# A mixture-of-experts kernel: at most two weight pieces of an expert under way, and one wait of the down projection moved by two matmuls

## Chip, core and metric

The kernel runs on one core of a Trainium2 chip. The metric is the device time of one execution, in microseconds (us).
## What is computed

4096 tokens of width 512 first go through a linear layer with a low-rank adapter per batch. The result, called H, goes through a mixture of experts: a router picks 6 of 64 experts for each token, each expert is a gated MLP of hidden width 352, and a shared MLP of width 704 and the input are added. Cut to the part that the change touches:

```python
buf = zeros((E, C, D)).at[se, pos_c].add(where(valid, x[st], 0))  # rows of each expert
g = einsum('ecd,efd->ecf', buf, w_gate)
u = einsum('ecd,efd->ecf', buf, w_up)
eo = einsum('ecf,edf->ecd', silu(g) * u, w_down)
gathered = eo[se, pos_c] * (sw * valid)[:, None]
y = zeros_like(x).at[st].add(gathered)
```

## The kernel before

The first 634 us make H, the routing, the list of tiles and the shared MLP. The rest, some 1760 us, is the expert stage, and the change is in it alone. There an expert's rows are cut into tiles of 128; this run has 223 tiles, three or four for most experts. Every f32 operand of a matmul is split into a high and a low half (`wh`, `wl` for weights, `xgh`, `xgl` for rows, `hh`, `hl` for the hidden values), and a product is three matmuls: high by high, high by low, low by high.

For tile g the engines do this:

- POOL gathers the tile's 128 rows of H into `xg` by an indirect DMA (L904), as soon as PE has transposed the rows that lay in `xg` before. It also adds finished rows to the output by an indirect DMA (L921). Both go through POOL's DMA queue, q0 in the profile.
- PE: `gate_up(g)` is four chunks (k = 0 to 3) of six matmuls into `g_ps` and `u_ps`. At k = 2 it waits for `hl_ready` of the tile before, at k = 3 for the gather of tile g + 1 (`xg_loaded`). Then come the four transposes of the rows of tile g + 1 (`transpose_rows`, L1045, into `xt_ps`), then `down` of tile g - 1 (three chunks of three matmuls into `o_ps`), then three transposes of tile g's hidden values (L1076, into `ht_ps`), then `gate_up(g + 1)`.
- ACT: silu of `g_ps`, the high half of the next rows (`xgh`, L946), the high half of the hidden values (`hh`), and then some of the eight chunks of the next expert's weights: `wh` (L961). Before those it waits until the expert's weights have landed.
- DVE: `hm` = silu times up (L1011), the low half of the next rows `xgl` (L989), two loads of table words into registers (L863), a wait for `d_done`, which PE sets at the end of `down` (L996, whose instruction is the one shown as L873), the scaled output `eo` of tile g - 1 (L1000), then the low half `hl` of the hidden values (L1022, L1023), which PE awaits at k = 2, then the low half of the weight chunks (`wl`, L1006).
- SP: loads an expert's weights, 2.1 MB, in four pieces of 544 KB each (L101, queue q1), into one of two buffers, as soon as DVE has split the expert that lay there (`wl_ready`). In the trace it issues the four pieces half a microsecond apart.

`down` waits at the first matmul of its third chunk (n == 2) for both `hm_ready` and `xgl_ready` of the tile (`wait_turned`): what follows `down` needs them. All orders are written out by hand; no planner moves anything.

Of the kernel before, what the change touches and what calls it, by code (L numbers as in the profile page):

```python
# [4 lines left out]
P = 128  # L5
TOK, D = 4096, 512
BATCH, SEQ = 16, 256
KD = D // P
E, TOPK = 64, 6
# [28 lines left out]
def moe_kernel(nc, xT, xn, WT, AT, BT, scal, idx, gwT, cst, pad, shg, shd, wE, out):  # L38
# [12 lines left out]
    with top:  # L51
# [37 lines left out]
        raw16, wh16, wl16 = (t[:].rearrange("p (n c) -> p n c", c=CH) for t in (w_raw, wh, wl))  # L89
        xg = sb(top, "xg", [P, D])  # L90
        idxc = [sb(top, f"idxc{p}", [P, 1], i32) for p in range(2)]
        w_loaded = [sem(f"w_loaded{p}") for p in range(2)]
        wh_ready, wl_ready = sem("wh_ready"), sem("wl_ready")
        y_stored, added = sem("y_stored"), [sem(f"added{p}") for p in range(2)]
        idx_ready, xg_loaded = sem("idx_ready"), sem("xg_loaded")
# [1 line left out]
        def load_expert(sp, e, par, parts=range(NLD)):  # L97

            for n in parts:
                a = par * WROW + n * LD  # L100
                sp.dma_start(w_raw[:, a:a + LD], wE[e, :, n * LD:(n + 1) * LD]).then_inc(w_loaded[par], 16)  # L101

        def split_mm(out_, lh, ll, rh, rl, first, last):

# [5 lines left out]
        with ExitStack() as ctx:  # L110
# [150 lines left out]
            with nc.Block() as block:  # L261
# [155 lines left out]
                def _(act):  # L417
# [58 lines left out]
                    def group(n, first, last):  # L476
                        for f, (f0, fw) in enumerate(FSC):
                            act.wait_ge(sgu_done, 6 * n + f + 1)

                            if f >= 2 or not first:  # L480
                                act.wait_ge(sm_ready, 6 * n + f - 1)
                            act.activation(sg[f % 2][0:fw, :], sg_ps[f % 2][0:fw, :], ACT.Silu).then_inc(ssilu_done, 1)
                            if f == 0 and not first:

                                act.wait_ge(so_done, 4 * n)
                            act.wait_ge(sm_ready, 6 * n + f + 1)
                            act.copy(smh[0:fw, f, :], sm[f % 2][0:fw, :]).then_inc(smh_ready, 1)
                        if last:

                            act.wait_ge(w_loaded[0], 16 * NLD)  # L490
                            for q in range(NCH):
                                act.copy(wh16[:, q, :], raw16[:, q, :]).then_inc(wh_ready, 1)
                        else:
                            columns_hi(n + 1, False)
# [354 lines left out]
        with ExitStack() as ctx:  # L849
# [26 lines left out]
            with nc.Block() as block:  # L876
                @block.sync
                def _(sp):
                    load_expert(sp, 1, 1, [3])
                    with sp.Fori(1, E // 2) as i:  # L880
                        for par in range(2):

                            sp.wait_ge(wl_ready, NCH * (2 * i + par - 1))
                            hold(sp, "sp")
                            load_expert(sp, 2 * i + par, par)
                    for par in range(2):
                        sp.wait_ge(w_loaded[par], 16 * NLD * (E // 2))

                    sp.sem_inc(w_loaded[0], 16 * NLD)

                @block.gpsimd
                def _(pool):
# [47 lines left out]
                @block.scalar  # L940
                def _(act):
                    total = tiles(act)

                    def rows_hi(g):
                        act.wait_ge(tx_done, g + 1)
                        act.copy(xgh[:], xt_ps[:]).then_inc(xgh_ready, 1)  # L946

                    rows_hi(0)

                    def split_weights(g, word, fresh):  # L950

                        qb = act.snap(word & 1023)
                        e = act.snap(qb >> (NCH.bit_length() - 1))
                        act.wait_ge(w_loaded[0], ((e + 2) >> 1) * (16 * NLD))
                        act.wait_ge(w_loaded[1], ((e + 1) >> 1) * (16 * NLD))
                        if not fresh:

                            act.wait_ge(d_done, (word >> 20) + g)
                        with act.Fori(qb, (word >> 10) & 1023) as q:  # L960
                            act.copy(wh16[:, q % (2 * NCH), :], raw16[:, q % (2 * NCH), :]).then_inc(wh_ready, 1)  # L961

                    def slot(g, last=False):
                        act.wait_ge(gu_done, g + 1)
                        act.activation(gs[:], g_ps[:, 0:F], ACT.Silu).then_inc(silu_done, 1)  # L965
                        if not last:
                            rows_hi(g + 1)
                            word = field(act, g + 1, T_WORD, 0, (1 << 21) - 1)
                        act.wait_ge(th_done, g + 1)
                        act.copy(hh[:, 0:2 * P], ht_ps[:, 0:2 * P])  # L970
                        act.copy(hh[0:96, 2 * P:3 * P], ht_ps[0:96, 2 * P:3 * P]).then_inc(hh_ready, 1)
                        if not last:

                            split_weights(g + 1, word, False)

                    split_weights(0, field(act, 0, T_WORD, 0, (1 << 21) - 1), True)
                    slot(0)
                    with act.Fori(1, total - 1) as g:
                        slot(g)
                    slot(last_tile(act), True)  # L980
# [60 lines left out]
                def _(pe):  # L1041
# [3 lines left out]
                            last = nc.tensor.transpose(xt_ps[:, k * P:(k + 1) * P], xg[:, k * P:(k + 1) * P], ident[:])  # L1045
                        last.then_inc(tx_done, 1)

                    def wait_turned(g):

                        pe.wait_ge(hm_ready, g + 1)  # L1050
                        pe.wait_ge(xgl_ready, g + 2)

                    def down(g, par, after):
                        for n, (f0, fw) in enumerate(FC):
                            if n == 2:
                                after()
                            o = par * WROW + DN0 + n * D
                            last = split_mm(o_ps[:], hh[0:fw, f0:f0 + P], hl[0:fw, f0:f0 + P],
                                            wh[0:fw, o:o + D], wl[0:fw, o:o + D], n == 0, n == len(FC) - 1)
                        last.then_inc(d_done, 1)  # L1060

                    def gate_up(g, par, first):
# [16 lines left out]
                    def expert(e, par, g0, first=False):  # L1079

                        pe.wait_ge(wl_ready, NCH * (e + 1))
                        gate_up(g0, par, first)
                        end = pe.value_load(bnd[0:1, bass.ds(e, 1)], min_val=1, max_val=E * CT)
                        transpose_rows(g0 + 1)
                        if first:
                            wait_turned(g0)
                        else:
                            down(g0 - 1, 1 - par, lambda: wait_turned(g0))
                        transpose_h(g0)  # L1090
                        with pe.If(end > g0 + 1):
                            with pe.Fori(g0 + 1, end) as g:
                                gate_up(g, par, False)
                                transpose_rows(g + 1)
                                down(g - 1, par, lambda: wait_turned(g))
                                transpose_h(g)
                        return end

# [6 lines left out]
                        expert(2 * i + 1, 1, expert(2 * i, 0, g0))  # L1105
                    last = last_tile(pe)
                    pe.wait_ge(hl_ready, last + 1)
                    down(last, 1, lambda: None)

# [52 lines left out]
```

## Time and profile before

| | |
|---|---|
| median of three runs | 2413.12 us (2409.83 to 2414.72) |
| profiled execution: time, span | 2416.37 us, 2414.2 us |
| PE busy, share of the span | 2213.6 us, 92% |
| DVE, ACT, POOL busy | 1219.0, 812.2, 967.9 us |
| chain that ended last, by engine | PE 52%, DMA 18% (all of it the gather into `xg`) |
| mean granted clock of PE | 0.973 |

The rows below come from five views. The view of waits gives total us, times and longest us. The timeline gives start, duration, engine, line, operation and tiles, and in brackets the idle time of the engine before it with the releaser that the profile infers. The view of a source line gives duration in ns (min/median/max) and the starts of the first and the last instruction in the stretch, or the times from issue to landing of its DMAs. The view of DMA queues gives packets, MB and the share of 16 engines' time that they took; q0 is POOL's queue, q1 SP's.

### The profile page before, as it was taken

How to read it: one execution, taken by the hardware profiler on the slowest of the kernel's cores; microseconds unless marked ns; L12 is line 12 of the kernel's file. 1: busy time of each engine (PE TensorE's matmuls, PEld its weight loads, DVE VectorE, ACT ScalarE, POOL GpSimd, SP SyncE). 2: the span in 40 equal slices, each digit the busy share in tenths (PEclk: the TensorE clock that was granted, in tenths of full speed). 3: DMA queues.
4: the chain of work that ended last, by engine and by line, in shares of the span. 5: the costliest groups of instructions: out<-in, count | busy, mean ns of one | idle time of the engine just before them, and what ended most of it. 6: DMA issues, size and time to landing. Idle time of an engine off the chain costs nothing.

```text
span 2414.2 us, 49421 instructions
## 1 busy us (share of the span) xinstructions
PE 2213.6 (92%) x11667; PEld 1870.8 (77%) x11668; DVE 1219.0 (50%) x2321; ACT 812.2 (34%) x1701; POOL 967.9 (40%) x1151
## 2 busy tenths in 40 slices
PE   6999999999899999989998999899989989989897
PEld 5887777777688877777877887778777777777786
DVE  6787433223454555545555455455555554545454
ACT  3343121112233333333333333333333333333332
POOL 5777740000234444434434443344434433434334
PEclk8999999999899999999999999999999999999998
DMA  6343112212555555555555455555565565555543
GB/s 231 117 131 123 54 53 74 82 52 81 177 137 142 140 143 143 145 165 140 143 150 164 109 143 157 158 139 141 142 172 143 150 168 138 141 137 140 169 102 69
DMA packets 122550, 320.00 MB, mean 133 GB/s; under 512 B 20513, under 2 KB 29473, under 8 KB 121314
## 3 DMA queue, kind: packets, MB, share of 16 engines
q0 software_dynamic: 57568, 122.92, 25.6%
q1 hardware_dynamic: 64962, 196.82, 22.7%
q8 instruction: 11, 0.18, 0.0%
q14 instruction: 9, 0.07, 0.0%
HBM read 234.54 MB, written 85.66 MB: 133 GB/s over the span
## 4 chain that ended last, share of the span: by engine, by line
PE 52%; DMA 18%; issue 3%; POOLq 1%; POOL 0%; DVE 0%; ACT 0%; DVEq 0%
DMA xg<-H_rows,idxc 18%; PE o_ps L105 6%; PE g_ps L105 6%; PE o_ps L106 5%; PE o_ps L107 5%; PE u_ps L106 5%; PE g_ps L106 5%; PE g_ps L107 5%; PE u_ps L105 5%; PE u_ps L107 5%; PE xt_ps L1045 4%; PE ht_ps L1076 2%; POOLq L863 1%; DMA out_dram<-eo,idxd 0%; POOL out_dram L921 0%
## 5 line engine op out<-in xcount | busy, mean ns | idle before, releaser
L921 POOL DMA_INDIRECT out_dram<-eo,idxd x224 | 409.6, 1829 | 472.1 <-DVE eo L1000 394.7
L105 PE MATMUL g_ps<-wh,xgh 128*128 128x352 f32 x892 | 325.2, 365 | 137.5 <-DMA xg<-H_rows,idxc 128.5
L904 POOL DMA_INDIRECT xg<-H_rows,idxc x224 | 223.5, 998 | 493.9 <-PE xt_ps L1045 246.9
L1000 DVE TENSOR_SCALAR eo<-o_ps,wT 128x512 f32 (+1 forms) x223 | 167.4, 751 | 411.3 <-DMA out_dram<-eo,idxd 212.0
L1006 DVE TENSOR_TENSOR wl<-w_raw,wh x512 | 366.1, 725 | 3.8 <-ACT wh L961 3.7
L1011 DVE TENSOR_TENSOR hm<-gs,u_ps 128x352 f32<-128x352 f32 x223 | 116.2, 521 | 436.1 <-ACT gs L965 436.1
L105 PE MATMUL o_ps<-wh,hh 128*128 128x512 f32 (+1 forms) x669 | 308.4, 461 | 20.0 <-DVE hl L1023 1.7
L961 ACT CAST wh<-w_raw x512 | 302.7, 644 | 37.4 <-issue 30.3
L105 PEld LDWEIGHTS g_ps<-wh,xgh 128*128 128x128 f32 x892 | 168.9, 189 | 176.3 <-DMA xg<-H_rows,idxc 146.7
L965 ACT ACTIVATE gs<-g_ps 128x352 f32<-128x352 f32 x223 | 103.6, 465 | 585.3 <-PE u_ps L107 585.3
L107 PE MATMUL u_ps<-wh,xgl 128*128 128x352 f32 x892 | 291.0, 326 | 0.0
L107 PE MATMUL g_ps<-wh,xgl 128*128 128x352 f32 x892 | 290.4, 326 | 0.0
L106 PE MATMUL u_ps<-wl,xgh 128*128 128x352 f32 x892 | 290.4, 326 | 0.0
L106 PE MATMUL g_ps<-wl,xgh 128*128 128x352 f32 x892 | 290.4, 326 | 0.0
L105 PE MATMUL u_ps<-wh,xgh 128*128 128x352 f32 x892 | 289.8, 325 | 0.0
L106 PE MATMUL o_ps<-wl,hh 128*128 128x512 f32 (+1 forms) x669 | 270.0, 404 | 0.0
L107 PE MATMUL o_ps<-wh,hl 128*128 128x512 f32 (+1 forms) x669 | 269.2, 402 | 0.0
L970 ACT CAST hh<-ht_ps 128x256 fp32r<-128x256 f32 x223 | 83.1, 373 | 493.8 <-PE ht_ps L1076 493.8
L396 POOL DMA_INDIRECT slot_token<-pair_now,scI_now x192 | 204.6, 1066 | 67.4 <-issue 53.3
L105 PEld LDWEIGHTS o_ps<-wh,hh 128*128 128x128 f32 (+1 forms) x669 | 130.8, 196 | 117.5 <-issue 103.4
L106 PEld LDWEIGHTS g_ps<-wl,xgh 128*128 128x128 f32 x892 | 170.9, 192 | 0.0
L107 PEld LDWEIGHTS u_ps<-wh,xgl 128*128 128x128 f32 x892 | 169.8, 190 | 0.0
(204 smaller groups left out, 3801.4 us busy)
## 6 DMA issues: line engine op xcount, KB each, us to landing
w_raw<-wE_dram SPq DMA_DIRECT2D x256, 544.0 KB, 6.5
xraw<-xT_dram SPq DMA_DIRECT2D x16, 512.0 KB
H_rows<-H_s SPq DMA_DIRECT2D x16, 512.0 KB
H_cols<-HT_s SPq DMA_DIRECT2D x16, 512.0 KB
wt_raw<-H_cols SPq DMA_DIRECT2D x8, 1024.0 KB
xraw<-xn_dram SPq DMA_DIRECT2D x32, 256.0 KB, 2.7
out_dram<-xraw SPq DMA_DIRECT2D x32, 256.0 KB
xg<-H_rows,idxc POOLq DMA_INDIRECT x225, 3.4
```

The costliest lines, as they stand in the source:

```text
L105: nc.tensor.matmul(out_, lh, rh, start=first, stop=False)
L106: nc.tensor.matmul(out_, lh, rl, start=False, stop=False)
L107: return nc.tensor.matmul(out_, ll, rh, start=False, stop=last)
L396: pool.indirect_dma_start(out=slot_d, out_offset=bass.IndirectOffsetOnAxis(ap=scI_now[par][:, n:n + 1], axis=0), in_=pair_now[par][:, i, k ...
L904: pool.indirect_dma_start(out=xg[:], out_offset=None, in_=H_d, in_offset=bass.IndirectOffsetOnAxis(ap=idxc[par][:], axis=0)).then_inc(xg_l ...
L921: pool.indirect_dma_start(out=out, out_offset=bass.IndirectOffsetOnAxis(ap=idxd[par][:], axis=0), in_=eo[:, par * D:(par + 1) * D], in_off ...
L961: act.copy(wh16[:, q % (2 * NCH), :], raw16[:, q % (2 * NCH), :]).then_inc(wh_ready, 1)
L965: act.activation(gs[:], g_ps[:, 0:F], ACT.Silu).then_inc(silu_done, 1)
L1000: dve.tensor_scalar(eo[:, bass.ds((g & 1) * D, D)], o_ps[:], wT[:, bass.ds(col, 1)], None, ALU.mult).then_inc(eo_ready, 1)
L1006: dve.tensor_tensor(wl16[:, q % (2 * NCH), :], raw16[:, q % (2 * NCH), :], wh16[:, q % (2 * NCH), :], ALU.subtract).then_inc(wl_ready, 1)
L1011: dve.tensor_tensor(hm[:], gs[:], u_ps[:, 0:F], ALU.mult).then_inc(hm_ready, 1)
L1045: last = nc.tensor.transpose(xt_ps[:, k * P:(k + 1) * P], xg[:, k * P:(k + 1) * P], ident[:])
```

## The change

Two semaphores for each of the two buffers replace one: pieces 0 and 2 count on one half, 1 and 3 on the other. SP issues pieces 0 and 1 at once, piece 2 when piece 0 has landed, and piece 3 when piece 1 has. Who waits for an expert's weights now waits for both halves. In `down`, the wait for `hm_ready` stays at the first matmul of the third chunk; the wait for `xgl_ready` goes to the third matmul of that chunk, the last of `down`.

```diff
-        w_loaded = [sem(f"w_loaded{p}") for p in range(2)]
+        w_loaded = [[sem(f"w_loaded{p}_{h}") for h in range(2)] for p in range(2)]
...
-                sp.dma_start(w_raw[:, a:a + LD], wE[e, :, n * LD:(n + 1) * LD]).then_inc(w_loaded[par], 16)
+                sp.dma_start(w_raw[:, a:a + LD], wE[e, :, n * LD:(n + 1) * LD]).then_inc(w_loaded[par][n % 2], 16)
+
+        def wait_weights(eng, par, n):
+
+            for h in range(2):
+                eng.wait_ge(w_loaded[par][h], n * (16 * NLD // 2))
...
-                            load_expert(sp, 2 * i + par, par)
+                            for n in range(NLD):
+                                if n >= 2:
+
+                                    sp.wait_ge(w_loaded[par][n % 2], (2 * i + 1) * 16)
+                                    hold(sp, "sp")
+                                load_expert(sp, 2 * i + par, par, [n])
...
-                        act.wait_ge(w_loaded[0], ((e + 2) >> 1) * (16 * NLD))
-                        act.wait_ge(w_loaded[1], ((e + 1) >> 1) * (16 * NLD))
+                        wait_weights(act, 0, (e + 2) >> 1)
+                        wait_weights(act, 1, (e + 1) >> 1)
...
-                    def wait_turned(g):
-
-                        pe.wait_ge(hm_ready, g + 1)
-                        pe.wait_ge(xgl_ready, g + 2)
-
-                    def down(g, par, after):
+                    def down(g, par, last_tile=False):
                         for n, (f0, fw) in enumerate(FC):
-                            if n == 2:
-                                after()
                             o = par * WROW + DN0 + n * D
-                            last = split_mm(o_ps[:], hh[0:fw, f0:f0 + P], hl[0:fw, f0:f0 + P],
-                                            wh[0:fw, o:o + D], wl[0:fw, o:o + D], n == 0, n == len(FC) - 1)
+                            if n == 2 and not last_tile:
+
+                                pe.wait_ge(hm_ready, g + 2)
+                            nc.tensor.matmul(o_ps[:], hh[0:fw, f0:f0 + P], wh[0:fw, o:o + D], start=n == 0, stop=False)
+                            nc.tensor.matmul(o_ps[:], hh[0:fw, f0:f0 + P], wl[0:fw, o:o + D], start=False, stop=False)
+                            if n == 2 and not last_tile:
+
+                                pe.wait_ge(xgl_ready, g + 3)
+                            last = nc.tensor.matmul(o_ps[:], hl[0:fw, f0:f0 + P], wh[0:fw, o:o + D], start=False,
+                                                    stop=n == len(FC) - 1)
                         last.then_inc(d_done, 1)
```

On PE, the end of `down` and the transposes behind it in the loop over an expert's tiles; first as it stood:

```order
L1050 REGISTER_ALU
L105 MATMUL o_ps<-wh,hh 128x512 [waits xgl_ready,hm_ready]
L106 MATMUL o_ps<-wl,hh 128x512
L107 MATMUL o_ps<-wh,hl 128x512
L1076 MATMUL ht_ps<-ident,hm 128x128 x2
```

and the same place now:

```order
L1064 REGISTER_ALU
L1065 MATMUL o_ps<-wh,hh 128x512 [waits hm_ready]
L1066 MATMUL o_ps<-wl,hh 128x512
L1070 MATMUL o_ps<-wh,hl 128x512 [waits xgl_ready]
L1088 MATMUL ht_ps<-ident,hm 128x128 x2
```

The matmuls stand in the same order; the wait for `xgl_ready` stands two matmuls later.

On SP, the loads of one expert of the loop, as they stood (the ISA rows of L101 set addresses):

```order
L101 ISA [waits wl_ready]
L101 DMA w_raw<-wE_dram 128x1088
L101 ISA
L101 DMA w_raw<-wE_dram 128x1088
L101 ISA
L101 DMA w_raw<-wE_dram 128x1088
L101 ISA
L101 DMA w_raw<-wE_dram 128x1088
```

and now:

```order
L101 ISA [waits wl_ready]
L101 DMA w_raw<-wE_dram 128x1088
L101 ISA
L101 DMA w_raw<-wE_dram 128x1088
L893 ISA
L101 ISA [waits w_loaded0_0]
L101 DMA w_raw<-wE_dram 128x1088
L101 ISA [waits w_loaded0_1]
L101 DMA w_raw<-wE_dram 128x1088
```

Pieces 0 and 1 are issued as before; pieces 2 and 3 stand behind a wait each.

## Rows read from the trace of the kernel before

**Rows 1.** Waits of PE, expert stage (634 us to 2396 us).
```profile
PE g_ps L105 <- DMA xg<-H_rows,idxc: 125.9, 61, 3.7
PEld o_ps L105 <- issue: 103.4, 210, 0.5
```
**Rows 2.** Four tiles as stretches, from the end of one `transpose_rows` to the next.
```profile
1504.00:1512.96 8.96, 7.30 (x41) 6.11 (x41) 3.84 (x7) 2.75 (x7) 2.98 (x4) 1.00 0.99 312
1512.96:1520.05 7.09, 7.00 (x41) 6.15 (x41) 4.58 (x8) 3.30 (x8) 3.22 (x4) 1.00 0.29 64
1527.15:1538.14 10.99, 8.78 (x41) 7.41 (x41) 4.22 (x8) 2.81 (x7) 3.24 (x4) 0.87 0.91 274
1927.74:1937.41 9.67, 7.28 (x41) 6.13 (x41) 3.89 (x7) 2.75 (x7) 3.23 (x4) 1.00 1.01 310
```
**Rows 3.** Timeline of an ordinary tile without a weight load, 1497.5 to 1501.6 us.
```profile
1497.55 0.69 DVE L989 TENSOR_TENSOR xgl<-xt_ps,xgh 128x512 fp32r<-128x512 f32 x1
...
1497.91 0.40 PE L107 MATMUL o_ps<-wh,hl 128*128 128x512 f32 x1
...
1498.39 0.47 PE L105 MATMUL o_ps<-wh,hh 96*128 96x512 f32 x1
...
1498.70 0.39 PE L106 MATMUL o_ps<-wl,hh 96*128 96x512 f32 x1
...
1498.93 0.39 PE L107 MATMUL o_ps<-wh,hl 96*128 96x512 f32 x1
...
1500.03 0.75 DVE L1000 TENSOR_SCALAR eo<-o_ps,wT 128x512 f32 x1 [1.79 <-DMA out_dram<-eo,idxd]
...
1500.38 1.20 ACT L961 CAST wh<-w_raw  x2 [0.16 <-issue]
...
1501.03 0.28 DVE L1023 TENSOR_TENSOR hl<-ht_ps,hh 96x128 fp32r<-96x128 f32 x1
...
1501.26 1.44 DVE L1006 TENSOR_TENSOR wl<-w_raw,wh  x2
...
1501.36 0.19 PEld L105 LDWEIGHTS g_ps<-wh,xgh 128*128 128x128 f32 x1
```
**Rows 4.** DVE's sequencer (lines 863, 873), 1497 to 1500.2 us, then 1513.3 to 1516.3 us.
```profile
L863 DVEq SEQ_ASSERT  x2: 23/23/23, 1498.4 to 1499.1; - x2
...
L873 DVEq FUSED_REGOPS  x1: 102/102/102, 1499.4 to 1499.4; - x1
...
L863 DVEq SEQ_ASSERT  x2: 23/23/23, 1514.3 to 1515.0; - x2
...
L873 DVEq FUSED_REGOPS  x1: 102/102/102, 1515.4 to 1515.4; - x1
```
**Rows 5.** Landing of one expert's four weight pieces: loads issued from 1502.95, from 1927.40.
```profile
DMA to landing us min/median/max: 4.1/7.0/8.6
...
DMA to landing us min/median/max: 5.1/6.7/8.7
```
**Rows 6.** The gather on the chain, in two tiles with a load; median of all gathers.
```profile
1504.88 6.37 DMA xg<-H_rows,idxc
...
1928.60 7.09 DMA xg<-H_rows,idxc
...
xg<-H_rows,idxc POOLq DMA_INDIRECT x223, 3.4
```
**Rows 7.** DMA queues in 1930 to 1932.5, 1932.5 to 1934.5, 1509 to 1511 us.
```profile
q1 hardware_dynamic: 256, 1.00, 102.2%
...
q1 hardware_dynamic: 147, 0.57, 70.6%
q0 software_dynamic: 73, 0.25, 30.7%
...
q1 hardware_dynamic: 152, 0.58, 70.9%
q0 software_dynamic: 80, 0.26, 32.2%
```

More of the change, by code:

```diff
@@ L488, in group @@
                         if last:
-                            act.wait_ge(w_loaded[0], 16 * NLD)
+                            wait_weights(act, 0, 1)
                             for q in range(NCH):
@@ L884, in _ @@
                             hold(sp, "sp")
-                            load_expert(sp, 2 * i + par, par)
+                            for n in range(NLD):
[3 more added lines that the diff above has]
+                                load_expert(sp, 2 * i + par, par, [n])
                     for par in range(2):
-                        sp.wait_ge(w_loaded[par], 16 * NLD * (E // 2))
-                    sp.sem_inc(w_loaded[0], 16 * NLD)
+                        wait_weights(sp, par, E // 2)
+                    for h in range(2):
+                        sp.sem_inc(w_loaded[0][h], 16 * NLD // 2)
                 @block.gpsimd
@@ L1086, in expert @@
                         if first:
-                            wait_turned(g0)
+                            pe.wait_ge(hm_ready, g0 + 1)
+                            pe.wait_ge(xgl_ready, g0 + 2)
                         else:
-                            down(g0 - 1, 1 - par, lambda: wait_turned(g0))
+                            down(g0 - 1, 1 - par)
                         transpose_h(g0)
@@ L1094, in expert @@
                                 transpose_rows(g + 1)
-                                down(g - 1, par, lambda: wait_turned(g))
+                                down(g - 1, par)
                                 transpose_h(g)
@@ L1107, in _ @@
                     pe.wait_ge(hl_ready, last + 1)
-                    down(last, 1, lambda: None)
+                    down(last, 1, True)
 def kernel(x, itok_B_0_6, L0_cond_W, L0_cond_A, L0_cond_Bm, L0_cond_scalings, L0_ffn_gate_w, L0_ffn_w_gate, L0_ffn_w_up,
```

## The prediction

> **What bounds the kernel now.** I read the waits of PE first, then tiles as stretches of time, then one tile's timeline, then DVE's sequencer, and last the DMA queues. PE is the engine to save time on, and in the expert stage it stops at two places: 61 times at k = 3 of `gate_up` for the gather into `xg`, 125.9 us in all, and 210 times at the third chunk of `down` for half a microsecond of weight-load idle [rows 1]. The first stop belongs to weight loads: there are 62 loads in the loop, each spoils about one tile. An ordinary tile takes 7.09 us; one with a load takes 9 to 11 [rows 2]. The second stop is in nearly every ordinary tile. There the first matmul of the third chunk starts 0.48 after the one before and holds the next back by 0.31, where the pace of `down` is 0.23: 0.79 - 0.46, some 0.32 us lost [rows 3]. `xgl` ends at 1498.24, so the late one of the two waits is `xgl`, not `hm` [rows 3].
>
> That 0.32 us is not simply the price. The next stop is k = 2: its weight load starts at 1501.36, 0.05 after `hl` ends at 1501.31 [rows 3], so the tile's length is set by `hl`, a chain on DVE: `eo` starts at 1500.03 and ends at 1500.78, then the two `hl` instructions. What starts `eo`? The profile names a DMA, but 1.79 us of idle before it are mostly register work. The last register work for the table words starts at 1499.1 and takes 23 ns; the instruction behind the wait for `d_done` starts at 1499.4 [rows 4], just after the last matmul of `down` ends at 1499.32 [rows 3]. So DVE's sequencer waits there about 0.2 us for PE, once its own step of under 0.1 is taken off. In the tile that follows a load it is 1515.0 against 1515.4, about 0.3 [rows 4]. The circle is: `xgl` stops `down`, `down` is late for `eo`, `eo` for `hl`, `hl` for k = 2.
>
> **The moved wait.** The third matmul now waits. At the pace of 0.23 it would start at 1497.91 + 3 × 0.23 = 1498.60, and `xgl` ended at 1498.24: it does not wait at all. `down` then ends 0.32 earlier, and DVE gains as much of it as its sequencer waited: 0.2 in an ordinary tile, 0.3 in the tile after a load. Beyond that DVE is bound by its own register work, and PE waits the rest at k = 2. In the 61 tiles that wait for the gather nothing is gained, since the gather is issued by POOL from `transpose_rows`, not from `down`. Of 223 tiles that leaves about 160, less the first few: 61 × 0.3 + 97 × 0.2 = 18 + 19 = 38 us. Ends: nothing, if the sequencer's gap at `d_done` were its own; 158 × 0.32 = 51, if all of the stop is won. I take 38, from the two gaps. What is late next in such a tile is DVE's sequencer, not the gather: issued 0.88 after the tile's start (1504.88 against 1504.00) and landing 3.4 later [rows 2, 6], it is there at 4.3, and k = 2 alone comes at 4.46 (1501.36 less 1496.90, one tile of 7.10 before 1504.00).
>
> **At most two pieces under way.** Loads come in two kinds, about half each. In one (1927.40) the rows being added to the output are already moving when the load starts; the gather is issued at 1928.60 and lands 7.09 us later [rows 6]. Between 1930 and 1932.5 the queues move 256 packets of weights and not one of POOL's, two pieces (128 rows each, a few packets are the semaphores'); from 1932.5 the gather moves together with more weights, 147 packets beside 73 [rows 7]. So the gather stands behind pieces 0 and 1 and then shares with piece 2. Now piece 2 is issued when piece 0 has landed, 5.1 after 1927.40 [rows 5], at about 1932.7, and begins to move only after that. The gather's 73 packets took up to 2.0 us with twice as many of weights beside them; without those it should need about 0.5 us less (an estimate between nothing and two thirds of the 2.0, low because the engines end piece 1 at different times). In the other kind (1502.95) the load moves first, then the added rows, then piece 1, then the gather from 1509 beside 152 packets of weights [rows 7]. Piece 0 lands at 1507.05 [rows 5]; piece 2 is issued at about 1507.3, well before 1509, so it is in the gather's way as before: 0.1 us. Sum: 30 × 0.5 + 31 × 0.1 = 18 us. A tile whose wait is long also lost clock: 1527.15 to 1538.14 has a granted clock of 0.87 (part of it at the lower of the two levels, 1.2 GHz) and takes 10.99, while 1927.74 to 1937.41 with the same late gather stays at 1.00 and takes 9.67 [rows 2]. That is 1.3 us; if three or four tiles are spared it, 4 us. Together 22 us. Ends: nothing or a small loss, if the pieces in flight don't matter; above, 125.9 us, if every gather landed after the usual 3.4 [rows 1, 6], which pieces 0 and 1 alone forbid. The value is near the lower end because those two pieces are what the gather waits behind first, and they are issued as before.
>
> By the Trainium skill, DMA: Bandwidth & Descriptors, section "Queues, rings and completion order", each DMA engine takes turns between the queue rows that have work, one packet of descriptors from one row before the next. All four pieces are on SP's one row, so by that rule the second part would be worth nothing. The trace agrees only in part: there is sharing after 1932.5, but none in the 2.5 us before it.
>
> **What else is added.** ACT has two more waits a tile before it splits weights, each with some register work, perhaps 0.1 to 0.2 us together (an estimate: DVE's comparable step at line 873 takes 102 ns [rows 4]). Its split starts at 1500.38, its first chunk is done near 1500.98 (two in 1.20), and DVE wants it at 1501.26 [rows 3]. That is 0.28 of cover, and `hh`, on which ACT waits before, itself comes 0.32 earlier now; without that cover the chunks of DVE would slip, not `hl`. SP has nothing in its queue but loads, and the loads' end comes later by 1 to 2 us: piece 3 can be issued only when piece 1 has landed. By the code, all tiles of one expert lie between a load's start and the first split of what it brings, so I put this at nothing.
>
> **Sum.** The profiled execution took 2416.4 us (span 2414.2). 2416.4 - 38 - 22 = 2356; the median of the runs is 3.3 below that execution, so 2353 in their terms.
>
> **Rivals.**
> - *Only the moved wait counts* (chance 0.18): queues take turns, piece 2 is always there in time, and the gather lands as late as before. For it: the second kind of load. Against it: the 2.5 us without a POOL packet. 2413 - 38 = 2375.
> - *Only the pieces count* (0.10): the gap at line 873 is the sequencer's own, `eo` starts as before, and PE waits at k = 2 for what it no longer waits in `down`. For it: `xgl` to `eo` is 1.79 idle, mostly register work. Against it: `d_done` falls right into the gap in both tiles [rows 3, 4]. 2413 - 22 = 2391. Neither counting has 0.04: 2413.
> - *The gather gets through far sooner* (0.10): with less in its way it lands about 1 us earlier in every load, and the clock holds in ten tiles more. 2413 - 38 - 61 - 13 = 2301. Against it: pieces 0 and 1.
> - *The load runs into the next tile's gather* (0.05): with two pieces at a time the last one moves later and meets the gather of the following tile, so that a load spoils two tiles. A spoilt tile costs at least 8.96 - 7.09 = 1.87 us [rows 2]; 61 of these are 114, and 2413 - 38 + 114 = 2489, slower. It decides once the last piece lands some 2 us later than now: it lands at 1504.5 + 8.6 = 1513.1 [rows 5], and the next gather, issued 0.9 after 1512.96, begins to move not much before 1515. With piece 3 issued after piece 1 landed, near 1510, I expect 1514.
>
> **Chances.** The forecast has 0.50, the rivals 0.47 as given, 0.03 for anything else. A difference under 0.2%, about 5 us, is what a measurement of this kernel can't tell from none. Faster: forecast and first three rivals, with a little taken off for sizes that come out near nothing, 0.89; same 0.06; slower 0.05. The likeliest case's own range is 2330 to 2375 (38 may be 25 to 51, 22 may be 8 to 35). The range of 8 in 10 takes in the first two rivals and most of the way to the third: 2312 to 2391.
>
> **What would show it.** The idle time of PE's weight loads at `o_ps` (103.4 us before) should vanish, and some 13 us of waiting (51 - 38) appear at k = 2 behind `hl`; an ordinary tile should take 6.85 to 6.9 instead of 7.09, and `eo` start at a fixed time after `xgl`. The wait of PE for the gather should fall from 125.9 to about 110, most of it in loads of the first kind. The fourth piece should land 1 to 2 us later than before. If ordinary tiles still take 7.09, the circle through `d_done` was misread; if the waits for the gather grow in number beyond 61, the loads have run into a second tile.

## The result: 131 us faster, more than twice what was forecast

The changed kernel takes 2280.5 us (median of four runs, 2274.0 to 2283.6), the kernel before, run beside it, 2411.5 (2400.2 to 2414.7): a ratio of 0.946, interval 0.942 to 0.950. The forecast of 2353 was 73 us too high, and the range ended at 2312. The profiled execution took 2280.5 us, with a span of 2278.3; the one of before had 2414.2.

Where the forecast looked first, the waits of PE in the expert stage of the changed kernel (total us, times, longest):

```profile
PE g_ps L110 <- DMA xg<-H_rows,idxc: 53.4, 73, 2.7
...
PEld g_ps L110 <- DVE hl L1034: 23.5, 80, 0.6
```

The wait for the gather fell from 125.9 us to 53.4, though it is there 73 times and not 61; the forecast said about 110 [rows 1]. The idle time of weight loads at `o_ps` (103.4 us) is gone, and 23.5 us of waiting behind `hl` at k = 2 have come up (forecast 13).

Five tiles of the changed kernel as stretches, and as the last line the stage from 634 to 2250 us as one stretch (us, then PE, PEld, DVE, ACT, POOL busy, PE clock, DMA share, GB/s). The first and the last two are tiles with the loads of the same three experts as those of before, the second follows on a load, the third is ordinary:

```profile
1439.12:1447.17 8.05, 7.23 (x41) 6.19 (x41) 3.79 (x7) 2.76 (x7) 2.99 (x4) 1.00 0.93 278
1447.17:1454.21 7.04, 7.02 (x41) 6.25 (x41) 4.44 (x8) 3.30 (x8) 3.18 (x4) 1.00 0.55 141
1454.21:1461.01 6.80, 6.80 (x41) 6.21 (x41) 4.62 (x8) 3.30 (x8) 3.29 (x4) 1.00 0.42 75
1461.01:1470.02 9.01, 7.24 (x41) 6.22 (x41) 3.76 (x7) 2.75 (x7) 3.82 (x4) 1.00 0.91 251
1836.55:1845.18 8.63, 7.27 (x42) 6.21 (x41) 3.76 (x7) 2.75 (x7) 3.79 (x4) 1.00 0.92 265
...
634.00:2250.00 1616.00, 1544.23 (x8795) 1371.33 (x8793) 891.73 (x1604) 641.06 (x1385) 730.38 (x880) 1.00 0.63 155
```

For the same three experts, tiles with a load went from 8.96, 10.99 and 9.67 us [rows 2] to 8.05, 9.01 and 8.63. The one that had run at a clock of 0.87 now has 1.00. An ordinary tile takes 6.80 here.

To see it for all tiles I took each tile from the end of one `transpose_rows` to the end of the next, leaving out the first two of the stage, and sorted them: 61 whose gather is the first one issued after a load's start, the 61 after these, and 99 others.

| mean us of a tile | with a load | the next | other | sum of the three, us |
|---|---|---|---|---|
| before | 9.97 | 7.24 | 7.11 | 1753 |
| after | 8.36 | 7.08 | 6.89 | 1624 |
| gained, all tiles of the kind | 98 | 10 | 21 | 129 |

The two profiled spans differ by 136 us. 129 of it lies in these tiles, and three quarters of that in the tiles with a load; most of the rest is in the two left out.

The timeline of that ordinary tile in the changed kernel (start, duration, engine, line, operation, in brackets the idle time before it):

```profile
1454.85 0.69 DVE L1000 TENSOR_TENSOR xgl<-xt_ps,xgh 128x512 fp32r<-128x512 f32 x1
...
1455.21 0.40 PE L1070 MATMUL o_ps<-wh,hl 128*128 128x512 f32 x1
...
1455.44 0.40 PE L1065 MATMUL o_ps<-wh,hh 96*128 96x512 f32 x1
...
1455.68 0.39 PE L1066 MATMUL o_ps<-wl,hh 96*128 96x512 f32 x1
...
1455.92 0.39 PE L1070 MATMUL o_ps<-wh,hl 96*128 96x512 f32 x1
...
1457.05 0.75 DVE L1011 TENSOR_SCALAR eo<-o_ps,wT 128x512 f32 x1 [1.50 <-DMA out_dram<-eo,idxd]
...
1458.05 0.28 DVE L1034 TENSOR_TENSOR hl<-ht_ps,hh 96x128 fp32r<-96x128 f32 x1
...
1458.38 0.19 PEld L110 LDWEIGHTS g_ps<-wh,xgh 128*128 128x128 f32 x1
```

and the sequencer of DVE there:

```profile
L868 DVEq SEQ_ASSERT  x2: 23/23/23, 1455.6 to 1456.3; - x2
...
L878 DVEq FUSED_REGOPS  x1: 102/102/102, 1456.4 to 1456.4; - x1
```

The matmuls of `down` keep their pace of 0.23 to the end; the stop of 0.32 us at the third chunk [rows 3] is gone. The register work on the table words ends at 1456.3 and the instruction behind the wait for `d_done` follows 0.1 later, where 0.3 to 0.4 lay between them before [rows 4]. `eo` starts 1.51 after the end of `xgl` (1457.05 less 1455.54), before it was 1.79; then PE waits for `hl` at k = 2.

DMA queues of the kernel before, from a load's start until the gather's last packet, for the loads of [rows 6] (1502.95 to 1511.25, then 1927.4 to 1935; packets, MB, share of 16 engines):

```profile
q1 hardware_dynamic: 467, 1.83, 63.3%
q0 software_dynamic: 224, 0.52, 25.2%
...
q1 hardware_dynamic: 485, 1.91, 63.4%
q0 software_dynamic: 223, 0.52, 34.9%
```

The same in the changed kernel for the same experts (1437.94 to 1445.1, then 1836.31 to 1843, then 1443.5 to 1445 alone), with the issues and landings of the first load's pieces:

```profile
q1 hardware_dynamic: 318, 1.24, 60.9%
q0 software_dynamic: 224, 0.52, 29.0%
...
q1 hardware_dynamic: 301, 1.17, 49.2%
q0 software_dynamic: 222, 0.52, 41.2%
...
q1 hardware_dynamic: 89, 0.32, 65.3%
q0 software_dynamic: 79, 0.26, 43.0%
...
L101 SPq DMA_DIRECT2D w_raw<-wE_dram x4: 333/333/333, 1437.9 to 1445.0; - x4
...
DMA to landing us min/median/max: 4.2/5.1/6.4
```

Before, 1.8 to 1.9 MB of an expert's 2.2 MB (four pieces of 544 KB, a KB being 1024 bytes) had gone by when the gather was through; now 1.2 MB, little more than the two pieces issued first. The fourth piece of the first load is issued 7.1 us after the load's start and lands 12.6 after it, where it had landed 10.1 after the start [rows 5].

The same for all loads, in the median, by the two kinds of the prediction. Where the load starts about 1 us before the tile (as from 1502.95; 29 loads), the gather's first packet comes 5.1 us after the tile's start before and 4.7 in the changed kernel, and its packets then take 1.7 and 1.2 us. Where the load starts about 0.35 before the tile (as from 1927.40; 29 loads), it is 5.1 and 4.5, then 2.6 and 1.8. In an ordinary tile of either kernel it is 2.6, then 1.3. The rows to be added, which stand ahead of the gather on POOL's queue, are through at the same time as before (4.0 in the first case, 2.3 and then 2.5 in the second), so they are not what moved it.

### The profile page after: what moved, and what is told of

Same layout as the page of the kernel before. It is cut to its first block, busy times and chain, and to the rows that moved or that the text cites. A ratio compares the mean times of both kernels' runs of the same rounds, so it can differ in the third digit from the quotient of the medians.

```text
span 2278.3 us, 49803 instructions
## 1 busy us (share of the span) xinstructions
PE 2158.5 (95%) x11667; PEld 1859.9 (82%) x11668; DVE 1213.4 (53%) x2321; ACT 811.1 (36%) x1701; POOL 989.2 (43%) x1151
## 4 chain that ended last, share of the span: by engine, by line
PE 47%; DMA 20%; issue 4%; POOLq 1%; DVE 0%; ACT 0%; POOL 0%; ACTq 0%; DVEq 0%
DMA xg<-H_rows,idxc 20%; PE g_ps L110 6%; PE g_ps L111 4%; PE g_ps L112 4%; PE u_ps L111 4%; PE u_ps L110 4%; PE u_ps L112 4%; PE o_ps L1065 4%; PE o_ps L1070 4%; PE o_ps L1066 4%; PE xt_ps L1056 4%; PE ht_ps L1088 2%; POOLq L868 1%; DMA out_dram<-eo,idxd 0%; POOL out_dram L932 0%
## 5 line engine op out<-in xcount | busy, mean ns | idle before, releaser
L932 POOL DMA_INDIRECT out_dram<-eo,idxd x224 | 434.4, 1939 | 421.6 <-DVE eo L1011 257.1
L110 PE MATMUL g_ps<-wh,xgh 128*128 128x352 f32 x892 | 333.7, 374 | 72.9 <-DMA xg<-H_rows,idxc 53.4
L1017 DVE TENSOR_TENSOR wl<-w_raw,wh x512 | 359.0, 722 | 8.8 <-ACT wh L972 4.2
L1065 PE MATMUL o_ps<-wh,hh 128*128 128x512 f32 (+1 forms) x669 | 285.6, 427 | 1.7 <-DVE hl L1034 1.7
L1070 PE MATMUL o_ps<-wh,hl 128*128 128x512 f32 (+1 forms) x669 | 264.3, 395 | 0.0
L1066 PE MATMUL o_ps<-wl,hh 128*128 128x512 f32 (+1 forms) x669 | 264.0, 395 | 0.0
L111 PEld LDWEIGHTS u_ps<-wl,xgh 128*128 128x128 f32 x892 | 168.3, 189 | 0.0
```

The lines of the kernel that those rows point to most:

```text
L110: nc.tensor.matmul(out_, lh, rh, start=first, stop=False)
L111: nc.tensor.matmul(out_, lh, rl, start=False, stop=False)
L932: pool.indirect_dma_start(out=out, out_offset=bass.IndirectOffsetOnAxis(ap=idxd[par][:], axis=0), in_=eo[:, par * D:(par + 1) * D], in_off ...
L1017: dve.tensor_tensor(wl16[:, q % (2 * NCH), :], raw16[:, q % (2 * NCH), :], wh16[:, q % (2 * NCH), :], ALU.subtract).then_inc(wl_ready, 1)
L1065: nc.tensor.matmul(o_ps[:], hh[0:fw, f0:f0 + P], wh[0:fw, o:o + D], start=n == 0, stop=False)
L1066: nc.tensor.matmul(o_ps[:], hh[0:fw, f0:f0 + P], wl[0:fw, o:o + D], start=False, stop=False)
```

## Experiments

All ratios are to the kernel before, run beside each set of four. The medians of before were 2419.4, 2423.8 and 2431.5 us in the three sets, so ratios are compared, not times. The expected times were reckoned from the first pair's 2411; a time "on that scale" is the ratio times 2411.5. The cuts of the edits leave out the semaphore counts and the first loads that go with them.

**Each part alone.** The first kernel has the moved wait and the old loads, the second the new loads and the old wait.

```diff
# e1: before, without the old wait for xgl_ready, with
+                            if n == 2 and not last_tile:
+                                pe.wait_ge(xgl_ready, g + 3)
                             last = nc.tensor.matmul(o_ps[:], hl[0:fw, f0:f0 + P], wh[0:fw, o:o + D], start=False,
# e2: before, with
+                                if n >= 2:
+                                    sp.wait_ge(w_loaded[par][n % 2], (2 * i + 1) * 16)
                                 load_expert(sp, 2 * i + par, par, [n])
```

> Only the wait for xgl_ready is moved; all four weight pieces are issued at once as before. Theory (the wait was in a circle xgl, down, eo, hl, k = 2, and DVE's register work bounds the tile next): ordinary tiles near 6.9 us instead of 7.09, tiles with a load as before, 2411 - 38 = 2373, ratio near 0.984. Rival (the wait has a larger share of the 131 us, since PE's lost time also moved loads and clock): 2340 or less.

> Only the limit of two pieces; the wait for xgl_ready stays at the first matmul of the third chunk. Theory (the gather's tile was mis-sized in the prediction, the limit is worth 131 - 38 = 93 us and not 22): ordinary tiles stay at 7.09, tiles with a load come from 9 to 11 down to 8.2 to 9, near 2318, ratio 0.961. Rival (the limit is worth 22 as predicted, and the two parts help each other): near 2389.

The wait alone: 2396.9 us, 0.989 (0.982 to 0.996), some 26 us and less than the theory's 38. The pieces alone: 2327.6 us, 0.962 (0.956 to 0.967), 93 us, as the theory had it. The rest, 0.962 to 0.946, is what the wait adds beside the pieces: 38 us. The waits of PE for the gather (125.9 us before) and the stage as one stretch; the first line is the stage of before, the others the wait alone:

```profile
634.00:2250.00 1616.00, 1474.29 (x8147) 1274.29 (x8148) 829.67 (x1484) 593.57 (x1281) 653.16 (x814) 0.98 0.55 146
...
PE g_ps L105 <- DMA xg<-H_rows,idxc: 130.8, 61, 3.9
...
634.00:2250.00 1616.00, 1477.01 (x8203) 1319.47 (x8203) 820.11 (x1493) 597.39 (x1290) 677.98 (x819) 0.96 0.55 147
```

and the pieces alone:

```profile
PE g_ps L110 <- DMA xg<-H_rows,idxc: 54.7, 66, 2.0
...
634.00:2250.00 1616.00, 1534.16 (x8566) 1319.90 (x8565) 884.85 (x1564) 624.65 (x1349) 705.19 (x856) 1.00 0.60 153
```

The wait for the gather belongs to the pieces, and so does the clock: weight loads of PE that took 0.33 us and not 0.19 (the lower level) number 164 in the stage before, 297 with the wait alone, 22 with the pieces alone, 23 with both. With the wait alone ordinary tiles gain what they do in the changed kernel (7.11 to 6.89), but tiles with a load go from 9.97 to 10.22.

**How much is issued ahead.** The changed kernel with three pieces under way, and with one; then with eight pieces of half the size, two under way.

```diff
+LIM = 3                     # e4: 1
-                                if n >= 2:
+                                if n >= LIM:
-                                    sp.wait_ge(w_loaded[par][n % 2], (2 * i + 1) * 16)
+                                    sp.wait_ge(w_loaded[par][n % LIM], i * (16 * CNT[n % LIM]) + 16 * (n // LIM))
# e7
-NLD = 4
+NLD = 8
-                                    sp.wait_ge(w_loaded[par][n % 2], (2 * i + 1) * 16)
+                                    sp.wait_ge(w_loaded[par][n % 2], i * (16 * NLD // 2) + 16 * (n // 2))
```

> The changed kernel with at most three pieces under way. Theory (what costs is piece 2, issued before the gather and moving beside it): piece 2 is again issued at once, so nearly all of the limit's gain goes, 2360 to 2375, and PE waits for the gather some 115 us again. Rival (each piece fewer under way gives its share): half way, near 2325.

> The changed kernel with one piece under way. Theory (the gather waits for the pieces that were issued before it, and then for nothing): it stands behind one piece in place of two, lands 1 us or more earlier in the tile in which the load begins, but the load takes about 4 x 4 = 16 us and meets the gathers of two more tiles with one piece each; the wait in the first tile falls below 0.7 us, that in the next two rises, 2260 to 2290 in all. Rival (any weights that move beside a gather cost the same, whatever their number): the load spoils three tiles, 2320 or more.

> The changed kernel with eight pieces of half the size, two under way. Theory (the gather waits for the bytes that were issued before it): half as much stands before it, in the kind of load where the rows to be added move first it lands about 1.3 us earlier, tiles with a load 7.4 to 7.8 in place of 8.17; but the load takes about 4 x 4 us as with one whole piece, and the next tile rises to 7.3 to 7.8: 2260 to 2300. Rival (what counts is that two pieces are in flight, not their size): tiles with a load stay at 8.2 and the longer load costs a little, 2290 to 2310.

Three pieces: 2384.4 us, 0.984 (0.978 to 0.990), near the wait alone and with 2373 on that scale in the theory's band; one: 2299.9, 0.950 (0.944 to 0.955), between the two bands, on that scale (2290) at the upper end of the theory's; halves: 2258.1, 0.932 (0.928 to 0.936), a little under the theory's band and the best of all, 1.4% of before's time under the changed kernel (0.946 less 0.932).

**Bytes or number of DMAs.** Half pieces issued in pairs, two pairs under way: the bytes of the changed kernel in the number of DMAs of the one before. Quarter pieces likewise: the bytes of the half pieces.

```diff
# e10: half pieces, with
-                                if n >= 2:
+                                if n >= 4 and n % 2 == 0:
-                                    sp.wait_ge(w_loaded[par][n % 2], i * (16 * NLD // 2) + 16 * (n // 2))
+                                    sp.wait_ge(w_loaded[par][n // 2 % 2], i * (16 * NLD // 2) + 32 * (n // 4))
# e11: the same, and
-NLD = 8
+NLD = 16
```

> Eight half pieces, issued in pairs, two pairs under way: as many bytes ahead of the gather as in the changed kernel (1.09 MB), as many issued DMAs as in the kernel before (four). Theory (the bytes issued ahead of the gather set how late it comes): 2265 to 2300, as the changed kernel. Rival (the number of issued DMAs ahead sets it): 2360 to 2400, as with four whole pieces under way and the moved wait.

> Sixteen quarter pieces, issued in pairs, two pairs under way: 544 KB ahead of the gather as with two half pieces, in four DMAs. Theory (bytes): 2250 to 2275. Rival (number of issued DMAs): 2350 or more. In between (2275 to 2310) the cost would be that of the loads landing later, with eight waits of SP for an expert.

Pairs of halves: 2278.5 us, 0.937 (0.935 to 0.940); pairs of quarters: 2290.1, 0.942 (0.940 to 0.944). The first lies within the theory's band, the second in the one between; on that scale they are 2260 and 2272, the first just under the theory's band, the second in it. Both are far from the rival's. All of these together, sorted by what is issued ahead (mean us of tiles as above; the wait is PE's for the gather; the weights are the MB from the load's start to the gather's last packet, medians of the loads like that of 1502.95, then of those like that of 1927.40, counted from the DMA records as in the fences above):

| issued ahead | MB | with a load | next | other | wait, times | weights before | ratio |
|---|---|---|---|---|---|---|---|
| four whole (e1) | 2.23 | 10.22 | 7.14 | 6.89 | 130.8, 61 | 1.75, 2.00 | 0.989 |
| three whole (e3) | 1.67 | 9.88 | 7.03 | 7.05 | 117.5, 62 | 1.58, 1.97 | 0.984 |
| two whole (after) | 1.11 | 8.36 | 7.08 | 6.89 | 53.4, 73 | 1.21, 1.18 | 0.946 |
| four halves (e10) | 1.11 | 8.38 | 6.92 | 6.94 | 49.5, 56 | 1.18, 1.20 | 0.937 |
| one whole (e4) | 0.56 | 7.55 | 7.88 | 7.07 | 29.0, 50 | 0.60, 0.64 | 0.950 |
| two halves (e7) | 0.56 | 7.43 | 7.24 | 7.12 | 7.4, 17 | 0.72, 0.79 | 0.932 |
| four quarters (e11) | 0.56 | 7.49 | 7.46 | 7.29 | 4.5, 7 | 0.77, 0.76 | 0.942 |

A tile with a load follows the bytes, not the number or the size of the DMAs. The step is between three and two whole pieces: holding back the fourth is worth little (10.22 to 9.88), holding back the third 1.5 us a tile. What differs at equal bytes is the other columns. One whole piece at a time makes a load so long (the last piece lands 18 to 19 us after the load's start, 13 in the changed kernel) that it meets the next tile's gather: 7.88. Fewer bytes ahead also mean a slower load, and the two were not varied apart on purpose; but one whole piece and two halves, with 18 to 19 us and 15 to 16 to the last piece, differ little in the tile with the load (7.55 and 7.43).

**The order in place of the amount.** SP waits until the tile's gather has landed, and then issues all four pieces (e6), or two, and two more after the following gather (e5).

```diff
                         for n in range(NLD):
-                                if n >= 2:
-                                    sp.wait_ge(w_loaded[par][n % 2], (2 * i + 1) * 16)
+                            if n in (0, 2):            # e6: n == 0 alone
+                                sp.wait_ge(xg_loaded, (g + 2 + n // 2) * 16)
                             load_expert(sp, 2 * i + par, par, [n])
```

> As e5, but all four pieces are issued at once when that gather has landed. Theory: the first tile is clean, but the next tile's gather, issued some 3.5 us later, stands behind pieces 2 and 3 and perhaps 1: one tile per load of 9 to 10 us again, 2340 to 2390. Rival (only the start of the load beside the gather was the trouble): as e5 or better.

> The changed kernel, but SP issues pieces 0 and 1 only when the gather of the tile in which the load would begin has landed, and pieces 2 and 3 when the gather of the tile after it has. Theory (a gather waits for the pieces issued before it that have not moved yet): no gather stands behind more than the tail of two pieces; tiles with a load near 7.0 to 7.2 in place of 8.2, 2200 to 2230. Rival (the weights cost the gather or PE their time wherever they move, since the DMA engines are shared): 2260 to 2300.

Four after the gather: 2384.7 us, 0.983 (0.979 to 0.987), in the theory's band; the 2.2 MB now stand before the gather of the tile that follows, and PE waits for that one 134.8 us (61 times). Two and two: 2284.0, 0.943 (0.939 to 0.946), where the theory wanted at most 2230. The time lies in the rival's band, but the gather doesn't pay for the weights: its wait is all but gone there, yet another has taken its place:

```profile
PE g_ps L110 <- DVE hl L1041: 49.9, 137, 0.6
...
PE g_ps L110 <- DMA xg<-H_rows,idxc: 7.4, 16, 1.1
...
PEld g_ps L110 <- DVE hl L1041: 99.6, 169, 0.9
```

Tiles with a load fall to 7.32 us, but the next rise to 7.37 and others to 7.33 (7.08 and 6.89 in the changed kernel): 64 us won, 61 given back. `hl` is late because `eo` starts later behind `xgl`, and that because DVE's loads of table words into registers (L868) are slower: of some 440 in the stage, 183 take over 0.5 us, in the changed kernel 63, with half pieces 139. The median of the changed kernel's is 0.30, the longest here 1.15. From the end of `xgl` to `eo` it is 2.06 us in the median where such a slow load lies between, 1.51 where none does. That these loads are slow is read from the trace; that they alone set the other tiles is argued.

**Taking the table words off that chain.** In the changed kernel one of the two loads was moved behind `hl` (e8), or both to the start of the tile's work on DVE, before it waits for silu (e12); the latter also in the half pieces (e9).

```diff
                     def slot(g, last=False):
+                        if not last:                                          # e9, e12
+                            word = field(dve, g + 1, T_WORD, 0, (1 << 21) - 1)
+                        col = col_of(g - 1)
                         dve.wait_ge(silu_done, g + 1)
...
                             rows_lo(g + 1)
-                            word = field(dve, g + 1, T_WORD, 0, (1 << 21) - 1)
...
-                            split_weights(word)                               # e8
+                            split_weights(field(dve, g + 1, T_WORD, 0, (1 << 21) - 1))
```

> The changed kernel, but DVE loads the table word for the weight split behind hl and no longer between xgl and eo. Theory (DVE's register work bounds the ordinary tile after the change): eo starts earlier until the wait for d_done or PE itself bounds, some 0.2 us less in each of about 160 ordinary tiles, 2245 to 2260; the weights' low halves come 0.5 us later. Rival (the tile is bound elsewhere, by PE and the gather): no change, 2275 to 2285.

> The changed kernel with both table words read by DVE at the start of the slot. Theory (with two whole pieces under way the gather is what the tiles with a load wait for, and a faster DVE only lets PE reach that wait sooner): ordinary tiles 6.75 or less, tiles with a load 8.4 or more, 2270 to 2310. Rival (DVE's chain bounds the changed kernel too): 2235 to 2260.

> Half pieces, two under way, and DVE reads both table words of a tile at the start of the tile's slot, before it waits for silu, in place of between xgl and eo. Theory (with the gather early, the tile is set by DVE's chain xgl, two word loads, eo, hl; a word load takes 0.30 us, but 0.5 to 1.1 when it falls beside POOL's issue of the gather): eo starts about 0.8 after xgl, the 82 us of waiting at k = 2 go, and the time is 2185 to 2220. Rival (the gather takes it back, as when one word load was moved in the changed kernel): waiting at k = 2 goes, waiting for the gather grows by as much, 2245 to 2265.

One word later: 2299.4 us, 0.949 (0.945 to 0.953), no gain, above both bands and nearer the rival's. Ordinary tiles do fall (6.89 to 6.78), but PE only comes sooner to a gather that is no sooner there, and tiles with a load rise from 8.36 to 8.73; the waits of PE for the gather:

```profile
PE g_ps L110 <- DMA xg<-H_rows,idxc: 83.2, 77, 2.8
```

Both words first: 2315.2, 0.951 (0.949 to 0.954). Ordinary tiles take 6.78 in the median (7.04 in the mean) and tiles with a load 8.69, near what the theory had; the time is above its band, on that scale (2294) within it. With half pieces: 2271.0, 0.933 (0.930 to 0.936), no better than halves alone; on that scale (2249) it lies in the rival's band, but neither theory held: the wait at k = 2 went and the gather did not take it up, but the table loads now stand ahead of another wait. The waits of PE with the half pieces as they were:

```profile
PE g_ps L110 <- DVE hl L1034: 29.3, 75, 0.6
...
PE g_ps L110 <- DMA xg<-H_rows,idxc: 7.4, 17, 1.7
```

and with both words first:

```profile
PE o_ps L1071 <- DVE hm L1029: 43.8, 60, 1.4
...
PE g_ps L110 <- DMA xg<-H_rows,idxc: 7.3, 16, 0.9
...
L868 DVEq TENSOR_LOAD <-tab x441: 298/305/1060, 638.6 to 2249.6; - x147
```

In 60 tiles `hm` now comes late: 65 of the 441 loads still take over 0.7 us, and 50 of the 60 tiles hold one. With whole pieces it is the same, 40.7 us in 59 tiles. That the slow loads are what delays `hm` is read from their place; it was not tried.

## Why the prediction was wrong, step by step

- **What bounds the kernel.** Right in kind: the two stops of PE were the two places where the time lay. But the two loads that I priced from (9.67 us for the first kind, 8.96 for the other [rows 2]) were mild ones. The mean tile of a load of the first kind (as from 1927.40) took 10.59 and that of the other (as from 1502.95) 9.26 (29 of each; three more loads start inside their tile, 10.87).
- **The moved wait, 38 us.** The mechanism is right, and the sum too beside the pieces: 0.962 to 0.946 is 38 us. The circle through `d_done` is as read: the weight-load idle at `o_ps` is gone, the sequencer waits 0.2 to 0.3 us less, ordinary tiles take 6.86 in the median where 6.85 to 6.9 was forecast. That the sum fits so well is in part luck: from the pieces alone to the changed kernel, ordinary tiles gain 21 us (forecast 19), the 61 after a load 11 (forecast 18), and tiles with a load 9 (forecast nothing). Alone the wait is worth less, 26 us: 21 in ordinary tiles, 6 in those after a load, while tiles with a load lose 15, and 297 weight loads at the lower clock in place of 164 go with that. That a faster ordinary tile would cost clock elsewhere was not in the sum; why it does was not tried.
- **At most two pieces under way, 22 us: the step that failed.** Measured alone, 93. For the first kind the prediction said "without those it should need about 0.5 us less", for the other "so it is in the gather's way as before: 0.1 us". I had taken the value near the lower end because the first two pieces "are what the gather waits behind first". They are, but what pieces 2 and 3 add behind them is not small: with four issued at once the gather was through only after 2.0 MB (first kind) and 1.6 MB (the other) of the expert's 2.2. With two, after 1.2 in both. In the profiles of before and of the pieces alone the gather's landing falls from 8.42 to 7.00 us after the tile's start in the first kind, from 7.43 to 6.44 in the other and from 8.28 to 7.15 in the three (means). 29 × 1.42 + 29 × 0.99 + 3 × 1.13 = 73 us, where I had 18; PE's wait for the gather falls by 71 (125.9 to 54.7). The kind that I had put at 0.1 is the one most in error, by a factor of ten.
- **Why piece 2 is not in the way.** In the kind of 1502.95 I set the issue of piece 2 (4.4 us after the load's start) against the gather's first packets and called it "well before". In the trace of the changed kernel the first packets beyond pieces 0 and 1 come 1.2 us after that issue (median), and the stream is thin at first: from 1443.5 to 1445, while the gather moves, 89 packets of weights stand beside 79 of POOL's; before it was 152 beside 80 [rows 7]. In that load the gather slips into the pause between a landing and the next piece's full stream; over all loads the weights that move while it does fall from 0.43 to 0.17 MB (this kind) and from 0.78 to 0.19 (the other), in the median.
- **The clock, 4 us.** 142 weight loads fewer at the lower level (164 less 22), each 0.33 in place of 0.19: 20 us, an estimate. With the 73 that is 93; tiles with a load gained 89 in that profile (9.97 to 8.51, 61 of them; 66 of the 164 slow weight loads of before lie in the tiles behind).
- **The load that runs into the next tile** (a rival at 0.05) happens in small: in 34 of the 61 tiles behind a load PE's weight loads now wait for the gather, 16 us in all, in none before. The forecast's sign for it, more than 61 waits of PE, was right (73: 55 in tiles with a load, 18 behind them). The fourth piece landed 2.5 us later than before in the load of 1502.95 and 3.5 later in that of 1927.40, where 1 to 2 was forecast. It costs less than the rival said, since what is left of a load at the next gather's issue is about one piece at most (0.64 of one in the median); with one piece at a time two pieces are left, and the same wait is 39 us.
- **What is added on ACT and SP.** At nothing, and so it came out: ACT's waits for weights are 10.6 us in all, none over 0.3, and DVE doesn't wait for ACT's chunks more than before.
- **The rivals.** "The gather gets through far sooner" (2301) was the true one, at 0.10; its 61 us for the gather and 13 for the clock were still below the 73 and 20 found. "Against it: pieces 0 and 1" weighed an obstacle that stays against one that goes, and took the second for almost nothing. The first is indeed the larger: in the first kind the gather landed 4.2 us later than in an ordinary tile (8.42 for 4.24 after the tile's start, means and median), of which 2.8 stayed with the pieces alone; but the 1.4 that went, in one kind, and the 1.0 in the other are four times the forecast.

By the Trainium skill, DMA: Bandwidth & Descriptors, section "Queues, rings and completion order", an engine takes turns between rows that have work. By that rule alone four pieces or two on one row should make no difference to a gather on another; the runs don't bear that out, for the pieces alone made 93 us. How the DMA engines chose between the two queues is not shown by any run.

## What to carry to other kernels

Here a small transfer that PE waits for was the later, the more bytes of large ones had been issued before it, though on another queue. In such a case issue a large load in a few small steps, each behind the landing of an earlier one, and let the size of what is ahead be set by the wait it causes, down to where the load meets the next small transfer. When such a wait is priced from a trace, count what has gone by at its end, over all its occurrences, and not only what stood ahead of its start in one of them. And a wait removed brings the next one up: here `hl` behind the table words of DVE, 64 us won in the tiles with a load and 61 given back in the others.

## What was not expected of the hardware

- A transfer on POOL's queue was through only after 1.6 to 2.0 MB (medians of the two kinds) of weights on SP's queue had gone by, though that queue's four DMAs were issued no more than 1.9 us before it in the two loads shown, the last of them in one partly after it. The time followed the bytes issued ahead (2.23, 1.67, 1.11, 0.56 MB: tiles of 10.2, 9.9, 8.4, 7.5 us), whether in one, two or four DMAs.
- A load of a table word into a register of DVE took 0.30 us in the median and up to 1.2. Nearly all of those over 0.5 us lie beside the issue of the gather by POOL (138 of 139 with half pieces), but most of the shorter ones do too (244 of 305); what decides is open. POOL's own table loads, which run at the same moment, are long with them (136 of the 139 lie beside one of over 0.5 us).
- PE's clock: the kernel with the moved wait alone has 297 weight loads at the lower level and a granted clock of 0.96 in the stage, the one with half pieces none and 1.00. The stops at k = 3 are 130.8 and 7.4 us. They are not all that counts: half pieces with both words first stop as little there (7.3 us), yet have 89 weight loads at the lower level, 80 of them in tiles with a load, and `hm` is waited for there.
